# Small statistics chains moved from VectorE to ScalarE, TensorE and GpSimd, and the mixing matmuls placed behind the second convolution

**Profile.** One profiled execution on the slowest core, in us unless ns is written; L12 is line 12 of the kernel. 1 busy time (PEld: TensorE's weight loads), 2 busy tenths in 40 slices (PEclk: granted clock), 3 DMA queues, 4 the chain that ended last, 5 costly groups with the idle time before them and its releaser, 6 DMA issues.

```text
span 891.3 us, 17386 instructions
## 1 busy us (share of the span) xinstructions
PE 764.4 (86%) x5546; PEld 718.1 (81%) x5546; DVE 595.3 (67%) x1265; ACT 476.8 (53%) x918; POOL 431.1 (48%) x416
## 2 busy tenths in 40 slices
PE   1677777769889898988989898997999999999997
PEld 1555556558888788887988887887999999999997
DVE  6699999955657567575776757555555555555553
ACT  1255555565456455555555555456555555555552
POOL 1677777725446445554454555453333333333332
PEclk9999998889999999999999999999899999999999
DMA  9755454023243243343333331111223222232323
GB/s 189 140 110 117 99 116 95 16 57 83 60 95 84 60 89 88 67 90 84 71 82 87 84 71 43 38 41 42 49 61 68 62 65 65 62 68 59 71 59 71
DMA packets 203149, 68.11 MB, mean 76 GB/s; under 512 B 137556, under 2 KB 203092, under 8 KB 203092
## 3 DMA queue, kind: packets, MB, share of 16 engines
q1 hardware_dynamic: 203092, 67.43, 34.8%
HBM read 33.85 MB, written 33.55 MB: 76 GB/s over the span
## 4 chain that ended last, share of the span: by engine, by line
PE 60%; DVE 17%; POOL 13%; issue 6%; ACT 2%; DVEq 0%; POOLq 0%; ACTq 0%
PE ps_conv L976 29%; PE ps_conv L980 14%; POOL xs L352 11%; PE ps_mix L892 9%; PE ps_out L968 4%; DVE st L668 3%; DVE st L550 3%; DVE carry L758 2%; DVE dev L613 2%; POOL total L379 2%; PE ps_in L905 2%; PE ps_small L882 1%; ACT x_paired L438 1%; DVE dev L618 1%; DVE x_sb L661 1%
## 5 line engine op out<-in xcount | busy, mean ns | idle before, releaser
L379 POOL TENSOR_TENSOR total<-x_paired,carry 128x256 f32<-128x256 f32 x256 | 188.3, 736 | 366.4 <-DVE carry L758 347.7
L480 ACT ACTIVATE carry_h<-carry 128x256 fp32r<-128x256 f32 x252 | 105.6, 419 | 298.3 <-DVE carry L758 298.3
L766 DVE TENSOR_TENSOR carry_l<-carry,carry_h 128x256 fp32r<-128x256 f32 x252 | 174.0, 690 | 90.6 <-ACT carry_h L480 90.6
L976 PE MATMUL ps_conv<-carry_h,wh 128*128 128x256 f32 x1280 | 221.7, 304 | 4.3 <-ACT carry_h L480 4.3
L758 DVE SCALAR_TENSOR_TENSOR carry<-ps_conv,rows 128x256 f32<-128x256 f32 x256 | 108.1, 422 | 163.4 <-PE ps_conv L980 158.5
L352 POOL TENSOR_TENSOR xs<-x_sb,rstd 128x512 f32<-128x512 f32 x104 | 193.5, 1886 | 39.5 <-DVE rstd L643 33.7
L438 ACT ACTIVATE x_paired<-ps_in,shift 64x512 f32<-64x512 f32 (+1 forms) x256 | 174.5, 682 | 68.4 <-PE ps_in L905 65.0
L976 PE MATMUL ps_conv<-carry_h,wl 128*128 128x256 f32 x1280 | 199.0, 286 | 0.0
L980 PE MATMUL ps_conv<-carry_l,wh 128*128 128x256 f32 x1280 | 198.9, 287 | 0.0
L976 PEld LDWEIGHTS ps_conv<-carry_h,wh 128*128 128x128 f32 x1280 | 180.2, 192 | 8.2 <-ACT carry_h L480 4.8
L976 PEld LDWEIGHTS ps_conv<-carry_h,wl 128*128 128x128 f32 x1280 | 175.0, 192 | 0.0
(11 more groups left out here) (92 smaller groups left out, 406.1 us busy)
## 6 DMA issues: line engine op xcount, KB each, us to landing
out_dram<-staged SPq DMA_DIRECT2D x256, 128.0 KB, 2.4
x_sb<-in_x_dram SPq DMA_DIRECT2D x52, 512.0 KB, 4.1
rows<-in_x_dram SPq DMA_DIRECT2D x12, 512.0 KB, 4.0
x_paired<-in_L_conv_W_dram SPq DMA_DIRECT2D x2, 80.0 KB, 2.9
x_paired<-in_L_conv_W_dram SPq DMA_DIRECT2D x2, 64.0 KB, 2.6
x_paired<-v_attention_centers_dram SPq DMA_DIRECT2D x1, 0.0 KB
x_paired<-v_attention_spreads_dram SPq DMA_DIRECT2D x1, 0.0 KB
bias_col<-v_token_proj_n_bias_dram SPq DMA_DIRECT2D x1, 0.5 KB, 5.7
```

The lines of the kernel that those rows point to most:

```text
L379: nc.gpsimd.tensor_tensor(total[s][:, :].rearrange("p (w j) -> p w j", w=WS), x1_rows(wave, it, i, 1, s * WS, WS)[:, 0, :, :], carry[s][:, ...
L766: nc.vector.tensor_tensor(carry_l[s][:, :, EDGE:EDGE + J], carry[s][:, :].rearrange("p (w j) -> p w j", w=WS), carry_h[s][:, :, EDGE:EDGE ...
L976: nc.tensor.matmul(ps_conv[:, s * BANK:s * BANK + SW], w[:, d, :], carry_h[s][:, :, d:d + J], start=(w is wh and d == 0), stop=False)
```

**Starting point.**

- median of three runs: 891.21 us
- the profiled execution's own time: 893.26 us
- its span: 891.3 us
- TensorE busy: 764.4 us (86%)
- VectorE busy: 595.3 us (67%)
- ScalarE busy: 476.8 us (53%)
- GpSimd busy: 431.1 us (48%)
- mean granted TensorE clock: 0.966

**Reference program.**

```python
def reference(x, centers, spreads, token_bias, conv_w):   # x: 16 x 64 x 128 x 64 (b, h, n, c)
    # posmap: softmax over n of a quadratic in (n - m), one 128x128 map for each of 4 heads
    g = gn(x)                                   # 32 groups of 2 channels, over h, n and the pair
    x = x + einsum('mns,bwnvs->bwmvs', posmap, g.reshape(b, w, n, v, s)) + token_bias
    g = gn(x)
    rows = g over h                             # scan over the 64 rows:
    carry = rows[0]                             #   carry = row + relu(conv1d(carry, W)), 9 taps, 64 channels
    return x + all carries
```

**Patch.** The inverse square root of the first statistics was made by ScalarE's square root, a reciprocal and a Newton step of three VectorE operations; it becomes one GpSimd power. The squares of the deviations (dev2, dev_c2) are made by ScalarE instead of VectorE, and their sum with the variances by a TensorE accumulation over one more matmul operand. shift2 is made by ScalarE. In the middle stage `mix_half` stands behind the second convolution of a step instead of between the two, and var1_of, shift1_of, mean_rstd1 and keep_shift1 change their places. The hunks that only declare tiles and semaphores are left out.

```diff
...
@@ -344,6 +337,12 @@
                 n = b * CH + c
                 if m == 0:
                     if c == 0:
+                        pool.wait_ge(var1_ready, b + 1)
+                        if not (isinstance(b, int) and b < 2):
+                            pool.wait_ge(mean_rstd_ready, b - 1)
+                        nc.gpsimd.tensor_tensor(rstd1[:, k, :], var1[:, :],
+                                                half_power[:, 0:1].to_broadcast([P, G]),
+                                                ALU.pow).then_inc(rstd1_ready, 1)
                         pool.wait_ge(rstd1_ready, b + 1)
                     if not (isinstance(n, int) and n < 2):
                         pool.wait_ge(mix_done, n - 1)
@@ -418,9 +417,20 @@
                 nc.scalar.activation(prob[:, s, :], score[:, s, :], ACT.Exp, bias=neg_max[:, s:s + 1],
                                      accum_out=exp_sum[:, s:s + 1]).then_inc(prob_ready, 1)
 
-            def std1_of(b):
-                act.wait_ge(var1_ready, b + 1)
-                nc.scalar.activation(std1[:, :], var1[:, :], ACT.Sqrt).then_inc(std1_ready, 1)
+            def dev2_of(b, halves=1):
+                act.wait_ge(dev_ready, b + 1)
+                nc.scalar.activation(dev2[:, 0:halves, :], dev[:, 0:halves, :], ACT.Square,
+                                     scale=math.sqrt(COUNT // halves)).then_inc(dev2_ready, 1)
+
+            def dev_c2_of(b):
+                act.wait_ge(dev_c_ready, b + 1)
+                nc.scalar.activation(dev_c2[:, :], dev_c[:, :], ACT.Square).then_inc(dev_c2_ready, 1)
+
+            def shift2_of(b):
+                act.wait_ge(rstd2_ready, b + 1)
+                act.wait_ge(minus_mean2_ready, b + 1)
+                nc.scalar.activation(shift2[:, bass.ds(b, 1)], minus_mean2[:, :], ACT.Copy,
+                                     scale=rstd2[:, bass.ds(b, 1)]).then_inc(shift2_ready, 1)
 
             def keep_in(b, k, wave, bw, c, first, count, free):
 
@@ -485,20 +495,28 @@
                         g = i // RG + 1
                         if not (last and g == GROUPS):
                             norm_rows(wave, it + g // GROUPS, g % GROUPS, (i % RG) * NS + s)
-                        if s == 0 and i == 7 and more:
-                            std1_of(b + 1)
+                        if b is not None and s == 0 and i == 4 and prev:
+                            dev_c2_of(b - 1)
+                        if b is not None and s == 1 and i == 6 and prev:
+                            shift2_of(b - 1)
                     if b is not None:
                         prep(b, e, i, prev, it)
-
-            std1_of(0)
+                    if i == 6 and more:
+                        dev2_of(b + 1)
+
+            dev2_of(0, 2)
             act.wait_ge(setup_done, 1)
             act.wait_ge(bias_loaded, 16)
             for b in range(W):
                 if b > 0:
                     keep_in(b - 1, (b - 1) % 2, 0, b - 1, CH - 1, 0, 4, None)
+                dev2_of(b + 1)
                 keep_in(b, b % 2, 0, b, 0, 0, 4, None)
-                std1_of(b + 1)
+                if b > 1:
+                    shift2_of(b - 2)
                 keep_in(b, b % 2, 0, b, 1, 0, 4, None)
+                if b > 0:
+                    dev_c2_of(b - 1)
                 keep_in(b, b % 2, 0, b, 2, 0, 4, None)
 
             def first_rows(wave, w):
@@ -508,8 +526,11 @@
             for w in range(W - 2):
                 first_rows(0, w)
             keep_in(W - 1, 1, 0, W - 1, CH - 1, 0, 4, None)
-            for w in range(W - 2, W):
-                first_rows(0, w)
+            shift2_of(W - 2)
+            first_rows(0, W - 2)
+            dev_c2_of(W - 1)
+            shift2_of(W - 1)
+            first_rows(0, W - 1)
             for e in range(2):
                 iteration(0, e, W + e, e, e > 0, True)
             with act.Fori(1, ITERS // 2 - 1) as pair:
@@ -519,8 +540,11 @@
                 iteration(0, ITERS - 2 + e, B - 2 + e, e, True, e == 0)
             keep_in(B - 1, 1, 1, W - 1, CH - 1, 0, 4, H)
             stage_out(H, 1)
-            for w in range(W):
+            for w in range(W - 1):
                 first_rows(1, w)
+            dev_c2_of(B - 1)
+            shift2_of(B - 1)
+            first_rows(1, W - 1)
             iteration(1, 0, None, None, False, False)
             with act.Fori(1, ITERS - 1) as it:
                 iteration(1, it, None, None, False, False)
@@ -604,44 +628,18 @@
 
             def dev_of(b, halves=1):
                 dve.wait_ge(mean1_ps, b + 1)
+                if not is_zero(b):
+                    dve.wait_ge(dev2_ready, b)
                 nc.vector.tensor_tensor(dev[:, 0:halves, :], st1[:, 0:halves, :, 1],
                                         mean1.unsqueeze(1).to_broadcast([P, halves, G]),
                                         ALU.subtract).then_inc(dev_ready, 1)
 
-            def dev2_of(b, halves=1):
-                dve.wait_ge(dev_ready, b + 1)
-                nc.vector.tensor_tensor(dev[:, 0:halves, :], dev[:, 0:halves, :], dev[:, 0:halves, :],
-                                        ALU.mult).then_inc(dev2_ready, 1)
-
-            def m2_of(b, halves=1):
-                dve.wait_ge(dev2_ready, b + 1)
-                nc.vector.scalar_tensor_tensor(dev[:, 0:halves, :], dev[:, 0:halves, :], float(COUNT // halves),
-                                               st1[:, 0:halves, :, 2], ALU.mult, ALU.add).then_inc(m2_ready, 1)
-
             def variance1(b, halves=1):
                 dve.wait_ge(var1_in_ps, b + 1)
+                if not is_zero(b):
+                    dve.wait_ge(rstd1_ready, b)
                 nc.vector.tensor_scalar(var1[:, :], var1_ps, float(halves) / COUNT, EPS, ALU.mult,
                                         ALU.add).then_inc(var1_ready, 1)
-
-            def guess1_of(b):
-                dve.wait_ge(std1_ready, b + 1)
-                nc.vector.reciprocal(guess1[:, :], std1[:, :]).then_inc(guess1_ready, 1)
-
-            def square1_of(b):
-                dve.wait_ge(guess1_ready, b + 1)
-                nc.vector.scalar_tensor_tensor(square1[:, :], guess1[:, :], -0.5, guess1[:, :],
-                                               ALU.mult, ALU.mult).then_inc(square1_ready, 1)
-
-            def ratio1_of(b):
-                dve.wait_ge(square1_ready, b + 1)
-                nc.vector.tensor_tensor(ratio1[:, :], square1[:, :], var1[:, :], ALU.mult).then_inc(ratio1_ready, 1)
-
-            def rstd1_of(b, k):
-                dve.wait_ge(ratio1_ready, b + 1)
-                if not (isinstance(b, int) and b < 2):
-                    dve.wait_ge(xs_ready, 2 * CH * b - 2 * CH)
-                nc.vector.scalar_tensor_tensor(rstd1[:, k, :], ratio1[:, :], 1.5, guess1[:, :],
-                                               ALU.add, ALU.mult).then_inc(rstd1_ready, 1)
 
             def mean_rstd1(b, k):
                 dve.wait_ge(rstd1_ready, b + 1)
@@ -678,20 +676,12 @@
                 if not is_zero(b):
                     dve.wait_ge(shift2_ready, b)
                 nc.vector.tensor_tensor(dev_c[:, :], mv[:, 0:1], mean2[wave], ALU.subtract).then_inc(dev_c_ready, 1)
-                nc.vector.tensor_copy(mean2_kept[:, :], mean2[wave]).then_inc(mean2_kept_ready, 1)
-                dve.wait_ge(dev_c_ready, b + 1)
-                nc.vector.scalar_tensor_tensor(var_p[:, :], dev_c[:, :], dev_c[:, 0:1], mv[:, 1:2],
-                                               ALU.mult, ALU.add).then_inc(var_p_ready, 1)
+                nc.vector.tensor_scalar(minus_mean2[:, :], mean2[wave], -1.0, None,
+                                        ALU.mult).then_inc(minus_mean2_ready, 1)
 
             def variance2(b, wave):
                 dve.wait_ge(var2_in_ps, b + 1)
                 nc.vector.tensor_scalar(var2[:, :], var2_ps[wave], EPS, None, ALU.add).then_inc(var2_ready, 1)
-
-            def shift2_of(b):
-                dve.wait_ge(rstd2_ready, b + 1)
-                dve.wait_ge(mean2_kept_ready, b + 1)
-                nc.vector.scalar_tensor_tensor(shift2[:, bass.ds(b, 1)], mean2_kept[:, :], -1.0, rstd2[:, bass.ds(b, 1)],
-                                               ALU.mult, ALU.mult).then_inc(shift2_ready, 1)
 
             def prep(b, e, bw, i, gap, prev, more):
 
@@ -699,7 +689,7 @@
                     stats2(b - 1, 1, bw - 1, 2, 1)
                 if i == 0 and gap == 1 and prev:
                     stats2(b - 1, 1, bw - 1, 2, 0)
-                if i == 1 and gap == 0 and prev:
+                if i == 1 and gap == 3 and prev:
                     keep_shift1(b, e)
                 if i == 2 and gap == 1 and prev:
                     stats2(b - 1, 1, bw - 1, 3, 0)
@@ -714,8 +704,6 @@
                     deviations2(b - 1, 1)
                 if i == 4 and gap == 3 and prev:
                     variance2(b - 1, 1)
-                if i == 6 and gap == 0 and prev:
-                    shift2_of(b - 1)
                 if more:
```

(69 more changed lines are left out.)

**After the run.** The edit hardly moved the run time (-0.39%).

Twenty runs gave a median of 888.11 us (885.97 to 889.36) against 891.61 us for twenty runs of the kernel before; the ratio is 0.9961, with a 95% interval of 0.9952 to 0.9970. The time lies outside the range of 826 to 866 us. The kernel is faster by 3.5 us, where 45 were forecast.

A forecast was written before the change was run, and what follows sets the result against it. The prediction took a chain of waits to bound the middle stage, VectorE the first and TensorE the last. Savings of 30 us in the middle and 15 in the first stage made 891 - 30 - 15 = 846 us, range 826 to 866.

The forecast's parts named there:

- a ring that set the middle stage's pace: Middle stage: GpSimd's total and product, TensorE's mixing, second convolution and VectorE's carry wait in turn, 6.3 us each step.
- 5.93 us of TensorE's work: Middle stage after the change: convolutions 1.83 each, mixing 1.13, transposes 0.44 and half of 0.88, averages about 0.26.
- The sum: Whole kernel: 891 us less 30 in the middle stage and 15 in the first, last stage unchanged, giving 846 us.
- The pace before: Middle stage of the old kernel: 73 halves of a step in 240 us, taken as 6.5 us a step.
- the sum's own bound: Middle stage: TensorE's own work of 5.93 us a step, said to give back some 37 us over 64 steps.
- an allowance for VectorE's fuller steps: Middle stage: VectorE's steps with six bn_stats and a mix_to_x1 need about 6 us, so 30 us were counted.
- with room to spare: First stage: ScalarE and GpSimd take over VectorE's small operations easily; a power precedes GpSimd's product, gain 2 us an image.
- the first stage gives back 15 us: First stage: moving small operations off VectorE, busy 74.51 of 75 us, saves 2 us an image, 15 for eight.
- only a power many times dearer could turn the sum: GpSimd's 128x32 power delays each product and TensorE 3 us or more, VectorE's carry queues; about 900 us; slower had 0.04.
- the other side: Whole kernel: the outcome that the change makes it slower, given a chance of 0.04.

**Why the prediction was wrong.**

The main cause is the length of one GpSimd instruction, the power that now makes the inverse deviations of an image. Over 128x32 it takes 5.49 us (median); cut to one column, with the inverse deviations of the other 31 groups left out, it takes 0.61 us, and with that alone changed the kernel takes 810.8 us in place of 888.1. The other 31 columns of sixteen powers thus cost 77 us of time, and the rest of the change had won about 80.

The stages below are these: the first prepares the eight images of wave 0, the middle one runs wave 0's recurrence in eight iterations of eight steps and prepares an image of wave 1 in each, and the last runs wave 1's recurrence alone.

- **That mixing between the convolutions closed a ring that set the middle stage's pace, and mixing behind them opens it: right.** With the mixing's place alone moved in the kernel before, the middle stage fell from 415.3 to 356.4 us and the whole to 834.1 us.
- **That a step is then bound by 5.93 us of TensorE's work: right in kind, too high in size.** The sum took mixing at 1.13 us, read behind a wait; without one it is 0.86 us. With the power cut to one column an iteration of eight steps takes 44.6 us, 5.58 a step, and mixing is 0.27 of the 0.35 us between. The pace before was also read too low: 73 halves of a step in 240 us are 6.58 us a step and not 6.5, so the sum's own bound gives back 41 us and not 37. The sum went on with 30, after an allowance for VectorE's fuller steps; the runs showed 59 with the mixing's place alone moved and 64 with the small chains moved too and the power over one column. VectorE's steps did not hold TensorE up: with the power over one column TensorE was busy for all 180 us of a window of the middle stage.
- **That GpSimd takes on the inverse square roots with room to spare: this is the step that failed.** Of up to 3.6 us of VectorE's work an image the sum kept 2 us as gain, which leaves the power under 2 us. The only row of a power there was had 0.57 us over 128x1, and no charge by the column was made. The measured lengths of 0.61, 3.00 and 5.49 us for 1, 16 and 32 columns make 0.16 us a column beyond the first. GpSimd's product over 128x512 takes 1.88 us, under 0.004 us a column: the power costs some forty times as much per column as the multiplication.
- **That the first stage gives back 15 us: wrong in sign.** Taking the small chains from VectorE is worth 21.5 us there (199.0 to 177.6 us, the chains as before against the moved ones with a power of one column). The 32-column power costs 32.5 us (177.6 to 210.1), because eight products, 13.4 us, and the two powers, 5.95, leave GpSimd almost no idle time in an image's 20.6 us. The stage grew by 11.3 us. What VectorE's squares cost was not their own work: the square of the deviations over 128x32 took 0.19 us at the shortest and 3.17 at the longest in the kernel before. Seven of these squares in the first stage took 1.33 to 3.17 us; each began while a GpSimd product ran and ended about 0.05 us after the end of one. The squares of 0.19 us began with no GpSimd instruction running. The Trainium skill, page "SBUF — State Buffer", section "🔬 SBUF: two separate sides", says that a VectorE instruction with two SBUF inputs and a GpSimd one that reads SBUF exclude each other for a whole instruction; these ends agree with it, but no run here tried it by itself.
- **That only a power many times dearer could turn the sum: nearly what happened.** This way to the other side was held for unlikely and priced, with VectorE's carry queueing as well, at about 900 us; the power was some ten times dearer, but the carry did not queue: in the middle stage, past its first two, no carry began later than 0.21 us after its convolution's end. In the middle stage the product arrives 8.87 us after the end of the iteration's last convolution, with 4.93 us of TensorE's work to hide it, so TensorE idles 3.94 us. It idles like this at seven borders between iterations, 27.0 us in all. In the one from 408.09 to 412.03 us the granted clock falls to 0.50, 1.2 GHz in place of 2.4, and stays there for 6.83 us: mixing, transposes and the first part of a convolution take 1.21, 0.84 and 0.69 us more. Of the 1.21 us of mixing, 0.27 is what it takes more behind a wait at full clock too (1.13 against 0.86), so about 2.5 us an iteration are the clock's. Idle and slower work together are 6.7 us, and the iteration is 6.6 us longer than with the power over one column (51.2 against 44.6). With the power over 16 columns the idle is 1.47 us, the clock stays at 1.00 and the iteration is 46.3 us; a power 2.5 us shorter should leave 8.87 - 2.5 - 4.93 = 1.4 us of idle.

The longest of the squares in the kernel before, with start and length in us, and the GpSimd product beside it, which ended at 137.81 us, 0.05 before the square:

```profile
134.69 3.17 DVE L613 TENSOR_TENSOR dev<-dev 128x32 f32<-128x32 f32 x1
...
135.97 1.84 POOL L352 TENSOR_TENSOR xs<-x_sb,rstd 128x512 f32<-128x512 f32 x1
```

The whole account, in us. In the middle stage the moved mixing gave 58.9, the moved chains about 5 (356.4 to 351.3), and the long power took 46.0. In the first stage the chains gave 21.5 and the power took 32.5. The gap grew by 2.5, and as it is 11.0 with only the mixing moved and 13.0 with the chains moved too, most of this goes with the chains; which of their instructions it is was not tried. The last stage is unchanged. By stages, 11.3 - 18.0 + 2.5 - 0.1 is -4.3 us, and the span fell by 4.4, from 891.3 to 886.9.

The two halves of the change can be told apart in the other direction too: with the chains moved and the mixing left between the convolutions the kernel takes 941.0 us, 5.6% slower than before. Moving the mixing carried most of the gain, and the power spent it.

**What to carry to other kernels.**

Before a small operation goes to another engine, price that operation in its real shape there; a row of the same operation over one column did not give the price of 32. Look at what stands behind it in that engine's queue, and at how much work its consumer has to hide it: a power of 5.5 us off the busiest engine still held up every product behind it. And take a duration for a bound from a row without a wait in front of it.

**What the runs showed of the hardware.**

- The GpSimd power: 0.61, 3.00 and 5.49 us (medians) over 128 partitions and 1, 16 and 32 columns, so close to a straight line of 0.16 us a column, where what it replaced (on VectorE a reciprocal of 0.34 us and three operations of 0.67, 0.19 and 0.19 in the middle stage, on ScalarE a square root of 0.22) took 1.6 us for 32 columns.
- TensorE's granted clock fell to half with the longer idles and not with the shorter ones: 3.74 to 3.94 us of idle brought 6.83 us at 0.50 at six borders of seven (3.41 at the first), which at the one looked at made about 2.5 us of slower work, each idle of about 2.2 us in the kernel before's middle stage brought half clock too, and idles of 1.27 to 1.71 us inside the middle stage brought none. The length of the single idle is not all of it: at the start of the middle stage in the kernel before, half clock followed one of 1.72 us. TensorE busy without a gap for 180 us kept 1.00.
- Four matmuls of 256 columns take 0.86 us on the chain in a stream and 1.13 behind a short wait at the same clock.
- The VectorE square over 128x32 took 0.19 us where no GpSimd instruction ran as it began, and 0.72 to 3.17 us where it began while a GpSimd instruction ran: it ended about 0.05 us after the end of one.
